# Attention outputs of two head groups turned together into the projection's operand in SBUF, in a decoder layer

## What was changed

VectorE no longer writes a buffer that is stored. GpSimd scales each group's blocks into one half (16 of every 32 columns) of `o_two`; once the odd group of a pair has been scaled there, VectorE turns `o_two` straight into `feat_a`, so the turn back runs once for two groups. Both DRAM tensors, their stores and loads, and their semaphores go. The rows of both output weights are reordered on the host to the new order of features. GpSimd's and VectorE's loops of self attention are unrolled; TensorE's and ScalarE's stay loops.

```diff
@@ new helpers @@
+PAIRS = NG // 2
+def chunk_given(n):
+    b, c = divmod(n, CPB)
+    return CPB * (PAIRS * (b + 1) - 1) + c + 1
...
-    o_self_d = nc.dram_tensor("o_self_d", [NN, P, S], F32, kind="Internal").ap()
-    o_cross_d = nc.dram_tensor("o_cross_d", [NN, P, S], F32, kind="Internal").ap()
...
-        o_nrm = carve(region_s, "s", [CPB, CH])
+        o_two = carve(region_s, "s", [CPB, CH])
@@ SyncE @@
-            def store_output(A, s, dst_d, n, c):
-                ...
-            def load_output(in_sems, src_d, n):
-                ...
-            def attention(A, s, dst_d, in_sems):
-                def pair(n):
-                    store_output(A, s, dst_d, n, 0)
+            def attention(A, s):
+                store_top_rows(A, s, 0, 0)
+                for n in range(NN):
                     if n + 1 < NN:
                         store_top_rows(A, s, n + 1, (n + 1) % RING)
                     if n + RING < NN:
...
                     zero_slots(n)
-                    store_output(A, s, dst_d, n, 1)
...
-            sync.wait_ge(n1.out_ready, NT)
-            for k in range(ITEMS_X):
-                n, c = divmod(k, CPB)
-                sync.wait_ge(xo_ready, k + 1)
-                sync.dma_start(o_cross_d[n, :, c * CH:(c + 1) * CH], o_nrm[:, c, :]).then_inc(xo_stored[c], 16)
-                if n in (NG, NN - 1):
-
-                    sync.wait_ge(xo_stored[c], 16 * (n + 1))
-                    load_output(oxT_in, o_cross_d, (0 if n == NG else CPB) + c)
             sync.wait_ge(xvalues_done, ITEMS_X)
+            sync.wait_ge(xo_ready, CPB * PAIRS * B)
             sync.wait_ge(bias_added, NT // TPC)
@@ GpSimd @@
+            def scaled_blocks(n, c):
+
+                blocks = o_blk[:, c, :].rearrange("p (q r) -> p q r", r=ROW)[:, :, 0:HD]
+                rec = o_rec[:, c, :, None].to_broadcast([P, CH // ROW, HD])
+                half = o_two[:, c, :].rearrange("p (q r) -> p q r", r=ROW)[:, :, HD * (n % 2):HD * (n % 2 + 1)]
+                return pool.tensor_tensor(half, blocks, rec, ALU.mult)
+
             def scale_output(s, n, c):
 
                 pool.wait_ge(s.rec_ready, CPB * n + c + 1)
-                ...
+                if n % 2 == 0 and n:
+                    pool.wait_ge(s.o_ready, CPB * (n // 2 - 1) + c + 1)
+                scaled_blocks(n, c).then_inc(s.o_scaled, 1)
...
-                with pool.Fori(0, LOOPS) as i:
-                    for q in range(RING):
-                        pair(RING * i + (q + 1), (q + 1) % RING)
-                pair(NN - 1, (NN - 1) % RING)
+                for n in range(1, NN):
+                    pair(n, n % RING)
...
             def scale_cross(k):
+                n, c = divmod(k, CPB)
                 pool.wait_ge(xrec_ready, k + 1)
-                ...
+                if n % 2 == 0 and n:
+                    pool.wait_ge(xo_ready, CPB * (n // 2 - 1) + c + 1)
+                scaled_blocks(n, c).then_inc(xo_scaled, 1)
@@ TensorE @@
-            def out_projection(g, n, w, in_sems):
-                pe.wait_ge(in_sems[n], 16 * KD)
+            def out_projection(g, n, w, given):
+                pe.wait_ge(given, chunk_given(n))
...
-                            pe.wait_ge(oT_in[st // TPC], 16 * KD)
+                            pe.wait_ge(s.o_ready, chunk_given(st // TPC))
@@ VectorE @@
                 def take_output(n, c):
                     v.wait_ge(s.values_done, A.slots + A.ns * n + A.last[c] + 1)
-                    v.wait_ge(s.o_ready, CPB * n + (c + 1))
+                    if n:
+                        v.wait_ge(s.o_scaled, CPB * (n - 1) + c + 1)
                     v.transpose(o_blk[:, c, :], PS[:, 6 + c, :]).then_inc(s.o_taken, 1)
...
                 def give_output(n, c):
+                    if n % 2 == 0:
+                        return
                     v.wait_ge(s.o_scaled, CPB * n + c + 1)
-                    v.wait_ge(s.o_stored[c], 16 * (n + 1))
-                    v.transpose(o_nrm[:, c, :], o_blk[:, c, :]).then_inc(s.o_ready, 1)
+                    b, k = n // NG, n % NG // 2
+                    at = (CPB * b + c) * CH
+                    v.transpose(feat_a[:, k, at:at + CH], o_two[:, c, :]).then_inc(s.o_ready, 1)
...
-                pair_turn(0)
-                with v.Fori(0, LOOPS) as i:
-                    for q in range(RING):
-                        pair_turn(RING * i + (q + 1))
-                pair_turn(NN - 1)
+                for n in range(NN):
+                    pair_turn(n)
...
                 if k >= CPB:
-                    v.wait_ge(xo_ready, k - 1)
+                    v.wait_ge(xo_scaled, k - 1)
                 v.transpose(o_blk[:, c, :], PS[:, 6 + c, :]).then_inc(xo_taken, 1)
...
             def give_cross(k):
                 n, c = divmod(k, CPB)
+                if n % 2 == 0:
+                    return
                 v.wait_ge(xo_scaled, k + 1)
-                if n:
-                    v.wait_ge(xo_stored[c], 16 * n)
-                v.transpose(o_nrm[:, c, :], o_blk[:, c, :]).then_inc(xo_ready, 1)
+                at = (CPB * (n // NG) + c) * CH
+                v.transpose(feat_a[:, n % NG // 2, at:at + CH], o_two[:, c, :]).then_inc(xo_ready, 1)
@@ host @@
+def _paired_rows(w):
+
+    return w.reshape(NG // 2, 2, GH, HD, -1).transpose(0, 2, 1, 3, 4).reshape(D, -1)
...
+        "w_out": _paired_rows(g["L0_attn_w_out"]),
+        "w_o": _paired_rows(g["L0_xattn_Wo"].T),
```

## The program it belongs to

```python
# B, S, D = 2, 1024, 256; 16 heads of 16; context of 77 rows; 16 experts, top 2
x = _layernorm(x + _L0_attn_ref(x, w_qkv, w_out, bandha_gate))       # causal self attention, gated queries
x = _layernorm(x + _L0_xattn_ref(x, ctx, ctx, mask, Wq, bq, Wk, bk, Wv, bv, Wo, bo))
x = _layernorm(x + _L0_ffn_ref(x, router_w, expert_bias, shared_w*, routed_w*))

# the end of both attentions, where the change acts
attn = jax.nn.softmax(scores, axis=-1)
out = jnp.einsum('bhqk,bhkd->bhqd', attn, v)
out = out.transpose(0, 2, 1, 3).reshape(B, T, D)
return out @ w_out                                                   # Wo.T and + bo in cross attention
```

## Where the time went without the edit

| | us |
|---|---|
| median of 3 runs (range) | 870.47 (870.38 to 871.87) |
| the profiled execution, its own time | 871.3 |
| its span in the trace | 869.5 |
| busy: TensorE matmul, VectorE, ScalarE, GpSimd | 766.1, 470.1, 293.3, 169.7 |

### Its profile

How to read it: one execution, slowest core, us unless ns; L and a number is a source line. 1 busy time by engine, 2 the same in 40 slices (tenths; PEclk the granted TensorE clock), 3 DMA queues, 4 the chain that set the end, 5 groups by cost and what they waited for, 6 DMA issues and landing times.

```text
span 869.5 us, 13088 instructions
## 1 busy us (share of the span) xinstructions
PE 766.1 (88%) x4050; PEld 392.8 (45%) x4051; DVE 470.1 (54%) x963; ACT 293.3 (34%) x453; POOL 169.7 (20%) x206
## 2 busy tenths in 40 slices
PE   4967658998988999989989868799999999989995
PEld 1633123333323333335561256465656666655563
DVE  1636748888868888335574575421134333332556
ACT  1522025455554554661107703011122222211221
POOL 5422011212212112241201200472000000017500
PEclk8988679999999999999977987999999999999998
DMA  9372920744725721230001349931022222213301
GB/s 273 132 148 81 208 53 14 122 69 81 122 42 99 116 62 61 63 87 22 2 5 61 118 138 360 360 139 49 0 69 90 84 85 90 85 61 106 104 24 48
DMA packets 82625, 85.59 MB, mean 98 GB/s; under 512 B 32702, under 2 KB 70411, under 8 KB 81035
## 3 DMA queue, kind: packets, MB, share of 16 engines
q1 hardware_dynamic: 74588, 72.28, 32.0%
q0 software_dynamic: 3072, 8.39, 3.0%
q10 hardware_dynamic: 4920, 4.35, 2.2%
HBM read 51.25 MB, written 33.42 MB: 97 GB/s over the span
## 4 chain that ended last, share of the span: by engine, by line
PE 46%; DVE 4%; DMA 3%; ACT 2%; issue 1%; SPq 0%; DVEq 0%; ACTq 0%
PE PS L1136 12%; PE PS L1178 9%; PE PS L1146 6%; PE PS L1197 5%; PE PS L1014 3%; DMA o_cross_d<-region_s 2%; PE PS L1030 2%; PE PS L1077 2%; PE PS L845 1%; PE PS L1168 1%; PE PS L1187 1%; ACT region_r L747 1%; PE PS L956 1%; PE PS L1112 1%; DMA feat_a<-o_cross_d 1%
## 5 line engine op out<-in xcount | busy, mean ns | idle before, releaser
L1306 DVE TENSOR_REDUCE tops<-PS 128x1 f32<-128x512 f32 (+3 forms) x304 | 185.8, 654 | 52.0 <-PE PS L831 32.0
L700 ACT ACTIVATE region_r<-PS 128x1024 f32<-128x1024 f32 (+2 forms) x192 | 146.0, 809 | 129.8 <-PE PS L873 129.3
L826 PE MATMUL PS<-region_r 96*128 96x512 bf16 (+3 forms) x384 | 115.5, 346 | 29.3 <-DVE tops L1306 22.6
L1136 PE MATMUL PS<-feat_b,region_s 128*128 128x512 f32 (+1 forms) x256 | 117.6, 605 | 0.8 <-DVE region_m L1667 0.8
L873 PE MATMUL PS<-region_r 128*128 128x512 bf16 (+3 forms) x384 | 89.7, 331 | 11.8 <-DMA region_r<-region_r 10.9
L826 PEld LDWEIGHTS PS<-region_r 96*128 96x128 bf16 x384 | 34.2, 99 | 134.9 <-DVE tops L1306 118.7
L1178 PE MATMUL PS<-region_r,region_m 128*128 x188 | 88.7, 594 | 0.4 <-ACT region_m L773 0.4
L887 PE MATMUL PS<-region_r 128*32 128x512 f32 (+3 forms) x768 | 81.5, 498 | 0.0
L576 POOL TENSOR_SCALAR_AFFINE_SELECT region_r<-region_r 128x512 f32<-128x512 f32 x64 | 40.6, 635 | 204.9 <-ACT region_r L700 204.9
L1615 DVE TENSOR_TENSOR region_w<-region_m,PS 128x512 f32<-128x512 f32 x32 | 21.9, 687 | 99.8 <-PE PS L1136 99.8
L1136 PEld LDWEIGHTS PS<-feat_b,region_s 128*128 128x128 f32 x256 | 49.8, 195 | 51.8 <-issue 50.3
(11 more groups left out here) (141 smaller groups left out, 873.2 us busy)
## 6 DMA issues: line engine op xcount, KB each, us to landing
region_r<-in_rw_dram SPq DMA_DIRECT2D x12, 1024.0 KB, 12.4
region_r<-q_parts_d SPq DMA_DIRECT2D x48, 128.0 KB, 4.8
region_r<-k_parts_d SPq DMA_DIRECT2D x48, 128.0 KB, 8.4
slots_x_d<-ntop SPq DMA_DIRECT2D x8, 768.0 KB, 10.6
region_m<-slots_x_d SPq DMA_DIRECT2D x47, 128.0 KB, 2.0
slots_y_d<-region_m SPq DMA_DIRECT2D x47, 128.0 KB, 1.7
o_self_d<-region_s SPq DMA_DIRECT2D x16, 256.0 KB, 2.1
o_cross_d<-region_s SPq DMA_DIRECT2D x16, 256.0 KB, 2.0
```

What stands on the lines that cost most here:

```text
L700: act.activation(probs[:, st % A.slots, 2 * hp:2 * hp + 2, q0:CH], PS[:, 2 + 2 * hp:4 + 2 * hp, q0:CH], ACT.Exp, scale=SCALE).then_inc(s.e ...
L826: mm = pe.matmul(bank[:, a * w:(a + 1) * w], q_st[0:A.max_rows, p, h0 + a, i * P:(i + 1) * P], k_st[0:A.max_rows, p, h0 + a, kc * CH:kc * ...
L1136: mm = pe.matmul(PS[:, 2 * (h % 2) + w, :], ws[:, k, h * P:(h + 1) * P], feat_b[:, k, bass.ds(n * CH, CH)], start=(k == 0), stop=(k == KD ...
L1306: v.tensor_reduce(tops[:, h0:h0 + nh, i, kc], PS[:, bank0 + k % 2, 0:nh * w].rearrange("p (a w) -> p a w", a=nh), AX.X, ALU.max).then_inc( ...
```

## Expected

The prediction took cross attention's end as a single chain through DMA, and self attention's loop as shared by VectorE and TensorE, neither full. It summed 870.5 - 8.2 - 2.8 = 859.5 us, between 856.0 and 863.5 us.

## Measured

Faster: a run takes 1.2% less time than it did.

The kernel after the change takes 858.22 us (median of 4 runs, 856.15 to 860.33), the kernel before beside it 870.42 us. The ratio is 0.9877 with an interval of 0.9841 to 0.9913. A second comparison gave 0.9867 (0.9830 to 0.9903), 857.32 us against 868.94. The prediction was 859.5 us, between 856.0 and 863.5. The profiled execution after the change took 856.15 us, its span is 854.4 us.

A forecast was written before the change was run, and what follows sets the result against it.

The forecast's parts named there:

- The first residual add comes 7.5 us earlier: End of cross attention: without stores, the add moves from 507.20 to near 499.7, 7.5 us earlier.
- The other 1.1 us: End of cross attention: without stores, the last value matmuls lose their own 1.09 us of waiting.
- The blocks of adds and norms behind it keep their length but for 0.7 us: Behind cross attention: four blocks, 22.35 us, are VectorE's own work; only the last's 0.71 us operand wait goes.
- The missed terms of the end: End of cross attention: the add 7.5 us earlier and the 0.71 us operand wait gone, 8.2 us together.
- Half of seven dropped turns, 2.5 us, is won in self attention: Self attention: seven dropped turns, 4.9 us, lie where VectorE finds row maxima; half, 2.5 us, was taken as won.
- Some tenths are won by the unrolled loops: Self attention: some tenths of a us won for the loop's branches, beside the 2.5 us from turns.
- The weights' loads come earlier and could disturb, or unrolled code could make the engines wait for instructions: Rival: loads some 16 us earlier or unrolled VectorE/GpSimd code cost over 11 us; about 873 us, chance of slower 0.03.

## Afterwards

### Why the prediction was right, and where its steps missed

The main cause is that the engines no longer wait for the round trip through DRAM at the end of cross attention. From the last value matmul to the end of the kernel it took 371.3, 370.6 and 371.6 us in three traces with the round trip as it was, and 361.2, 362.1, 362.0 and 360.6 us in four without, 9.7 us less in the mean. With the change in cross attention alone the kernel took 857.9 us, a ratio of 0.9855 (0.9810 to 0.9899), no worse than the whole change. With sixteen stores of 256 KB added to the changed kernel, for which no engine waited, it took 857.7 us, so the stores' traffic was not the price; loads for which nobody waits were not tried.

Point by point:

- **The first residual add comes 7.5 us earlier.** The prediction read 6.4 us of it from VectorE's waits for stores, and that holds: the add followed the value matmuls by 9.00 us before and by 2.43 us after, 6.6 us won. The other 1.1 us was TensorE's wait of 1.09 us before the last value matmuls, counted as lost to the stores. That step was wrong: the row of these matmuls names ScalarE as releaser, the same wait of 1.09 us stands in the trace after, and the stage from its first scores to its last values' end takes 42.33 us in both.
- **The blocks of adds and norms behind it keep their length but for 0.7 us.** This step missed, the other way. The four blocks took 22.35 us before and 20.08 us after, block by block 4.89, 6.00, 4.94 and 6.52 before, 5.20, 4.94, 4.92 and 5.02 after. The second block was held by TensorE: it had stood 5.88 us for the adds, and the clock granted to it then was lower, so that sixteen of the projection's matmuls took 6.38 us, where the sixteen before the wait took 3.72 us. The fourth had not only its 0.71 us wait for the operand; behind it the four adds were paced by the projection's matmuls, instead of finding them done. The windows of the kernel before (window and its length; busy us and count of TensorE, its weight loads, VectorE, ScalarE, GpSimd; granted clock; DMA share; GB/s):

```profile
498.00:507.00 9.00, 3.85 (x20) 2.96 (x16) 4.23 (x8) 0.39 (x1) 1.24 (x2) 0.96 0.41 148
507.00:518.00 11.00, 10.27 (x39) 8.71 (x40) 9.21 (x35) 1.57 (x4) 0.00 (x0) 0.72 0.36 106
...
507.00:512.00 5.00, 4.27 (x10) 3.50 (x11) 4.54 (x18) 0.30 (x1) 0.00 (x0) 0.50 0.43 123
...
514.00:518.00 4.00, 4.00 (x24) 3.64 (x23) 3.40 (x14) 1.27 (x3) 0.00 (x0) 1.00 0.20 41
```

  and of the kernel after, first two blocks and last two:

```profile
493.00:504.00 11.00, 11.00 (x56) 9.17 (x53) 9.72 (x33) 0.75 (x3) 0.62 (x1) 1.00 0.64 234
504.00:515.00 11.00, 10.14 (x70) 9.01 (x68) 9.79 (x38) 3.68 (x9) 0.00 (x0) 1.00 1.10 349
```

  TensorE was busy 3.85 of 9 us before, all of it in the first four, and in the next 11 us it was granted 0.72 in the mean: 0.50, its lower level of 1.2 GHz, from 507 to 512 us and 1.00, the higher one of 2.4 GHz, from 514 on. After the change it worked through and was granted 1.00. This makes 2.3 us where 0.7 was predicted: 1.1 us in the second block and 1.5 us in the fourth, less 0.3 us lost in the first. What follows to the end of the kernel differs by 1.3 us more in this pair, but that is scatter: over the eight traces it took 338.0 to 340.0 us, in no order of the change.
- **The missed terms of the end partly cancel.** Predicted was 8.2 us, as 1.1 + 6.4 + 0.7; measured is 0 + 6.6 + 3.5 in the pair (2.27 in the blocks, 1.26 behind them), 9.7 over the seven traces named above.
- **Half of seven dropped turns, 2.5 us, is won in self attention.** This step was wrong. With VectorE's loop unrolled and nothing else changed, its groups came 32.92 us apart with all sixteen turns in place, as after the whole change; self attention's whole part alone gave 32.92 too. The dropped turns and the dropped DRAM traffic are worth nothing there. TensorE's wait for the maxima, from which half the turns' time was to pass on, was 15.0 us before, 13.5 us after, and 12.7 us with the loop unrolled and every turn kept.
- **Some tenths are won by the unrolled loops.** Mis-sized: it was 4.0 us, 3.5 of them at one jump of VectorE's loop, where VectorE stood 2.42 us with nothing to wait for. The unrolled loop alone made the kernel 0.9951 (0.9924 to 0.9979) of its time, 864.9 us.
- **The weights' loads come earlier and could disturb, or unrolled code could make the engines wait for instructions.** These rivals of the prediction did not come about. Counted from the end of the value matmuls, SyncE issued the first of these loads after 2.59 us instead of 18.25 us, and no new wait shows beside the norms; the 2.8 us that TensorE stands once with no known releaser, in the first expert stage, are in both traces. It was the loop, not the unrolled code, that had a gap.
- **Something was lost that nobody counted**, 0.9 us: GpSimd now waits for the last turn before it clears its buffers, and its clearing meets the first norm (below). Together with it self attention's part is worth 3.1 us by the traces; measured alone it took 866.8 us, 0.9979 (0.9950 to 1.0007) of the time, which by itself is not clear of nothing.

So 859.5 us was near for partly wrong reasons, and in that lucky: 8.2 + 2.8 = 11.0 predicted, 9.7 + 3.1 = 12.8 by the traces, and 12.2 and 11.6 us measured in two comparisons. The sum by the traces leaves out the time up to the second group's maxima, 1.9 us less in the pair; its cause is open.

The four buffers tell how the round trip was made up. With stores and loads kept and only the stored outputs' ring made four deep, the kernel took 866.6 us, and the add came 5.24 us behind the value matmuls instead of 9.00. More room alone does not reach what the direct turn does: a wait of 2.90 us for a store and one of 2.04 us for an operand were left. The chain of the kernel before (start, us, what) shows why the stores were late:

```profile
486.16 1.99 DMA o_cross_d<-region_s
...
489.53 5.47 DMA o_cross_d<-region_s
...
496.27 5.69 DMA o_cross_d<-region_s
...
506.16 2.00 DMA o_cross_d<-region_s
...
509.45 5.67 DMA o_cross_d<-region_s
...
515.76 5.95 DMA feat_a<-o_cross_d
```

A store alone lands in 2.0 us. One that SyncE issued right behind the two loads of a chunk took 5.5 to 5.7 us. For the first and the last of the three SyncE waited before it issued the next loads; for the one at 496.27 us VectorE stood 5.15 us. The Trainium skill, "DMA: Bandwidth & Descriptors", Anatomy of one DMA, puts the fixed part of a DMA at about 2.0 us, mostly the receipt from the memory written, for DMAs that GpSimd issues. With its term for the bytes 256 KB would take 2.6 us, an estimate by that page; the lone stores of this trace, issued by SyncE, took 1.99 and 2.00 us in all, so the measured time is shorter.

### What to carry to other kernels

A buffer that is stored to DRAM and read back soon cost here not by its bytes but where its stage ends: look there for the engine that waits for a buffer's store, and for the transfers that share its queue. Before you count an instruction removed from a busy engine as won, look at the distance between repetitions of the loop: where it hides in slack, as here, the distance stays. And look at a long loop's jump in the timeline; one gap of some us for no known reason, at the same place each time, makes an unrolled body worth trying.

### What the runs showed of the hardware

**A loop's jump.** VectorE's loop holds three groups in its body and jumps back once between the fourth and fifth of eight. That group was 36.52, 36.43 and 36.38 us long in three traces with the loop and 33.00 otherwise; unrolled there was no such group. The jumps of TensorE's and ScalarE's loops, kept after the change, left no such mark. The DMA view of the kernel before, from 247.00 to 247.25 us, has one packet of q14, one of two queues that carry instructions (packets, MB, share of 16 engines):

```profile
q14 instruction: 1, 0.01, 12.8%
```

VectorE's last instruction before the gap ended at 246.57 us, so the packet started within 0.7 us of that. In the two other traces with the loop one starts as soon after VectorE stops. In the five traces without the loop this queue moved nothing from 245 to 310 us. Such packets also come while VectorE works, the next one between 249.50 and 249.75 us, and the view does not name the engine that fetches; but unrolling VectorE's loop alone took these away together with the gap. So the gap is probably a wait for instructions, which no experiment here tested by itself. The Trainium skill, "Advanced Engine Details and Errata", Control Flow Timing, gives an unconditional branch about 51 ns and a compare-and-branch about 108 ns; the 2.42 us of idle time here are far more, so it isn't the branch alone. The same page of the Trainium skill, ISA Cache, tells of two lines of 256 instructions each in the engines' instruction memory; no trace here shows which instructions lay in it.

**GpSimd's clearing holds a norm of VectorE.** In the kernel before, GpSimd's memset ran under the last turn, and the norm's first instruction started after most of it:

```profile
384.70 1.05 POOL L612 MEMSET region_r<- 64x1152 f32 x1
385.25 0.14 DVE L1432 RECIPROCAL rstd<-std 128x4 f32<-128x4 f32 x1
385.43 1.44 DVE L1436 TENSOR_SCALAR rows<-rows,mean_var,rstd 128x256 f32<-128x256 f32 x4
```

After the change it waits for that turn and starts with the norm, 0.12 us behind it by the profile:

```profile
379.58 2.28 DVE L1407 TENSOR_SCALAR rows<-rows,mean_var,rstd 128x256 f32<-128x256 f32 x4
379.70 1.05 POOL L583 MEMSET region_r<- 64x1152 f32 x1 [0.96 <-DVE feat_a L1355]
```

The norm instruction's rows by source, with min, median and max ns, before and after:

```profile
L1436 DVE TENSOR_SCALAR rows<-rows,mean_var,rstd x5: 395/403/475, 385.4 to 387.0; 128x256 f32<-128x256 f32 x5
```

```profile
L1407 DVE TENSOR_SCALAR rows<-rows,mean_var,rstd x5: 395/400/1322, 379.6 to 382.0; 128x256 f32<-128x256 f32 x5
```

One norm instruction took 1322 ns instead of some 400, and the first turn by TensorE came 0.9 us later. It is the same in all four traces with self attention's new turn (1322 to 1325 ns) and absent in the four without (473 to 476 ns at most), the one with VectorE's loop unrolled alone among them. The Trainium skill, "SBUF — State Buffer", Who interferes with whom, says that VectorE's copies and `tensor_scalar` in their two-port mode and GpSimd exclude each other for a whole instruction; the trace agrees, 0.9 us longer beside a memset of 1.05 us. By their starts VectorE came first, and yet it was VectorE that waited; the profile's starts don't show which of the two took the ports first. Letting GpSimd clear earlier or later was not tried.
